# Decoder layer: query parts stored and loaded one by one, gate work in other steps, and another order in the last batch

### What does this kernel compute?

```python
# x, ctx: (32, 256, 256) f32; 16 heads of 16; one key and one value head for all query heads
x = x + attn(layernorm(x))        # q = x wq + bq, softmax(q k^T / 16) v, then wo
x = x + xattn(layernorm(x), ctx)  # a scan over the 256 positions, all 32 batches at once:
def step(r, state, qt, kt, vt):
    r = decay * r + kt * vt
    inp = (qt * r) @ Wi.T + bi
    gate = sigmoid(inp @ Wg.T + bg)
    state = tanh((gate * state + (1 - gate) * inp) @ A.T + inp @ Bm.T)
    return r, state, state @ Wo.T + bo
x = x + ffn(layernorm(x))         # int8 by one scale of the whole tensor
```

### Which lines change?

- Each query part has a store and a signal of its own; the loads of the high part are issued as soon as its store has landed, those of the other parts after theirs.
- TensorE and ScalarE turn the weights ahead of slot 2 instead of slot 3.
- Of GATE, the product with Wg moves from step 10 to 12, its tanh from 11 to 13, the product with Bm from 13 to 14, VectorE's blend from 13 to 14 and its scaled gate from 14 to 15. The five key steps of VectorE end in step 9 instead of 10; one copy of ScalarE is made in step 9 instead of 10.
- In the last batches: blend and gate of the last but one are made in the next slot, behind the gating product of the last batch; the last batch's scan comes in steps 11 and 13 instead of 7, behind the residual sum and the moments; the drive rows of the first two chunks are loaded early for 31 batches, and the last batch's come straight from its tile.
- The first step of the recurrence, whose state is zero, has no products with the state.

```diff
-def slots(eng, body, weights=lambda: None, ahead=3):
+def slots(eng, body, weights=lambda: None, ahead=2):
...
+            def store_q(r, part, signal):
+                sp.dma_start(q_dram[r, part].rearrange("(m p) q -> p m q", p=P), qpart[:, part])\
+                  .then_inc(V(signal), 16)
+
+            def load_q(r, part):
+                for i, n in enumerate(Q_PART):
+                    if n == part:
+                        sp.dma_start(qx[HD * i:HD * (i + 1), r],
+                                     q_dram[r, part].rearrange("(h d) q -> d h q", d=HD)).then_inc(q_loaded[r], 16)
...
-                    wait_alone(sp, (V("q_low"), s.count(QKV, 1, 1)), (q_loaded[r], s.ring_count(QKV, 96) - 96))
-                    sp.dma_start(q_dram[r].rearrange("a (m p) q -> p (a m) q", p=P),
-                                 qpart[:, :, :, :].rearrange("p a m q -> p (a m) q")).then_inc(V("q_stored"), 16)
-                    wait_alone(sp, (V("q_stored"), s.count(QKV, 16, 16)),
+                    sp.wait_ge(V("q_high"), s.count(QKV, 1, 1))
+                    wait(sp, q_loaded[r], s.ring_count(QKV, 96) - 96)
+                    store_q(r, 0, "high_stored")
+                    wait_alone(sp, (V("high_stored"), s.count(QKV, 16, 16)),
                                (V("scores_ready"), s.count(QKV, STEPS, -3 * STEPS)))
-                    for i, part in enumerate(Q_PART):
-                        sp.dma_start(qx[HD * i:HD * (i + 1), r],
-                                     q_dram[r, part].rearrange("(h d) q -> d h q", d=HD)).then_inc(q_loaded[r], 16)
+                    load_q(r, 0)
+                    sp.wait_ge(V("q_mid"), s.count(QKV, 1, 1))
+                    store_q(r, 1, "mid_stored")
+                    sp.wait_ge(V("q_low"), s.count(QKV, 1, 1))
+                    store_q(r, 2, "low_stored")
+                    sp.wait_ge(V("mid_stored"), s.count(QKV, 16, 16))
+                    load_q(r, 1)
+                    sp.wait_ge(V("low_stored"), s.count(QKV, 16, 16))
+                    load_q(r, 2)
...
+                    sp.wait_ge(V("drive_ready"), B)
+                    for c in range(2):
+                        sp.dma_start(dblk[B - 1:P:B, c], drive[4 * c:4 * c + 4, 0, :]).then_inc(dblk_loaded[c], 16)
                     store_drive(s)
...
-                    if step == 10 and s.active(GATE):
+                    if step == 12 and s.active(GATE):
                         pe.wait_ge(V("inp_ready"), s.count(GATE, 2, 2))
                         bank_free(pe, D0_ORDER, s, 2)
                         dense(dbank[0], WgT, inp, V("d_gate"))
...
-                    if s.active(GATE) and step == (7 if last else 13):
+                    if s.active(GATE) and step == (7 if last else 14):
...
+                        if s.batch(GATE) == B - 1:
+
+                            blend(s.before())
+                            scale_gate(s.before())
...
-                    if step == 7 and s.batch(TAIL) == B - 1:
-                        for k in range(KD):
-                            scan(s, TAIL, k)
+                    if step in (11, 13) and s.batch(TAIL) == B - 1:
+                        scan(s, TAIL, step // 13)
...
+                    if c == 0 and q == 0:
+                        continue
```

More of the change, by code:

```diff
@@ L239, in bass_decoder_layer @@
             ln1_stats ln1_moments ln1_eps ln1_rstd xhat_ready xhatT_ready
-            q_biased q_high q_res q_mid q_low q_stored k_steps v_ready
+            q_biased q_high q_res q_mid q_low high_stored mid_stored low_stored k_steps v_ready
             max_scores max_taken max_row scores_ready probs_ready pv_ready pv_copied sums_inv heads_ready
@@ L243, in bass_decoder_layer @@
             csq_ready r_ready gated inp_ready th_ready gate_ready mixed mix_stored early_mix last_mixed late_mix drive_ready drive_stored kv_copied w8_cast
-            a_scaled a_parts state_zero gates_ready drive_turned u_high u_full u_low step_summed state_ready state_sorted rows_ready
+            a_scaled a_parts gates_ready drive_turned u_high u_full u_low step_summed state_ready state_sorted rows_ready
             x3_ready ln3_stats ln3_moments ln3_eps ln3_rstd xn3_ready amax_ready
@@ L352, in body @@
                     pl.wait_ge(V("q_res"), s.count(QKV, 1, 1))
+                    wait(pl, V("low_stored"), s.count(QKV, 16, 0))
                     pl.tensor_tensor(qpart[:, 2], qres[:, :, :], qpart[:, 1], ALU.subtract).then_inc(V("q_low"), 1)
@@ L497, in body @@
                 if s.batch(GATE) == B - 1:
+                    sp.wait_ge(V("drive_stored"), 16 * (B - 1))
+                    sp.wait_ge(V("t_ctx"), B)
+                    for c in range(2):
+                        for t in range(4):
+                            sp.dma_start(dblk[B * t:B * t + B - 1, c], drive_dram[4 * c + t, 0:B - 1, :])\
+                              .then_inc(dblk_loaded[c], 16)
                     sp.wait_ge(V("mix_stored"), 16 * (B - 1))
@@ L527, in load_drive @@
             def load_drive(n, c):
-                wait(sp, V("drive_turned"), n * 4 + (c - 1))
+                if 4 * n + c < 2:
+                    return
+                sp.wait_ge(V("drive_turned"), n * 4 + (c - 1))
                 sp.dma_start(dblk[:, c % 2], drive_dram[bass.ds(n * 16 + 4 * c, 4), :, :].rearrange("t b d -> (t b) d"))\
@@ L617, in body @@
             def body(s):
-                last = s.batch(GATE) == B - 1
+                last, nearly = s.batch(GATE) == B - 1, s.batch(GATE) == B - 2
                 for step in range(STEPS):
@@ L676, in body @@
                         turn4(attn, V("t_attn"))
[L677 to L680, removed]
                     if step == 7 and s.active(TAIL):
@@ L692, in body @@
                         ins.then_inc(V("d_wo"), 1)
+                    if s.active(GATE) and step == (8 if nearly else 6):
+                        pe.wait_ge(V("gated"), s.count(GATE, 1, 1))
+                        bank_free(pe, D1_ORDER, s, 1)
+                        dense(dbank[1], WiT, rT, V("d_inp"))
                     if step == 10 and s.active(QKV):
@@ L735, in turn_drive @@
                 if m == 0:
-                    pe.wait_ge(dblk_loaded[c % 2], 16 * (c // 2 + 1))
+                    pe.wait_ge(dblk_loaded[c % 2], 16 * (c // 2 + 5))
                 ins = pe.matmul(cbank[c % 3][:, m * P:(m + 1) * P], dblk[:, c % 2, m * P:(m + 1) * P], ident[:, :],
@@ L749, in mix_product @@
                 t = 4 * (c % HALF)
-                pe.matmul(cbank[c % 3][:, m * P:(m + 1) * P].rearrange("p (t b) -> p t b", b=B),
-                          AT[:, k, m * P:(m + 1) * P], mix_half[c // HALF][:, k, :, t:t + 4].rearrange("p b t -> p t b"),
-                          start=False, stop=False, skip_group_check=True)
+                ins = pe.matmul(cbank[c % 3][:, m * P:(m + 1) * P].rearrange("p (t b) -> p t b", b=B),
+                                AT[:, k, m * P:(m + 1) * P],
+                                mix_half[c // HALF][:, k, :, t:t + 4].rearrange("p b t -> p t b"),
+                                start=False, stop=False, skip_group_check=True)
+                if c == 0 and m == KD - 1 and k == KD - 1:
+                    ins.then_inc(V("step_summed"), 1)
             def fill_chunk(c, piece):
@@ L763, in step16 @@
                     acc = cbank[c % 3][:, 0:KD * P].rearrange("p (m t b) -> p m t b", m=KD, b=B)[:, :, q4, :]
-                    if not (last and i == 3):
+                    if c == 0:
+                        for piece in ((), (0, 1), (2,), (3,))[q4]:
+                            fill_chunk(c + 1, piece)
+                    elif not (last and i == 3):
                         fill_chunk(c + 1, q4)
@@ L768, in step16 @@
                         rows_quarter(n, i - 2, q4)
-                    pe.wait_ge(V("u_high"), n * 16 + (q + 1))
+                    if c == 0 and q == 0:
+                        continue
+                    pe.wait_ge(V("u_high"), n * 16 + q)
                     for rhs, ws in ((uh, 3), (ul, 2)):
@@ L773, in step16 @@
                             if rhs is ul:
-                                pe.wait_ge(V("u_low"), n * 32 + (2 * q + k + 1))
+                                pe.wait_ge(V("u_low"), n * 32 + (2 * q + k - 1))
                             for w in range(ws):
@@ L893, in body @@
                         act.wait_ge(V("q_biased"), s.count(QKV, 2, 2))
-                        wait(act, V("q_stored"), s.count(QKV, 16, 0))
+                        wait(act, V("high_stored"), s.count(QKV, 16, 0))
                         copy(qpart[:, 0], qf[:, :, :], "q_high")
@@ L904, in body @@
                         copy(attnT[:, :, :].rearrange("p k q -> p (k q)"), tbank[:, :], "attnT_ready")
[L905 to L911, removed]
                     if step == 11 and s.active(QKV):
@@ L916, in body @@
                              tbank[:, 0:KD * P].rearrange("p (k n) -> p k n", k=KD)[:, :, MROW:MROW + HD], "v_ready")
```

(53 more changed lines are left out.)

### Where does the old version spend its time?

The page is one execution under the profiler, slowest core; times in us unless marked ns, Lnnn a source line. Parts: engine busy times, 40 slices in busy tenths (PEclk is TensorE's granted clock), DMA queues, the critical chain, the costliest instruction groups (busy, mean ns, idle before and its releaser), DMA issues.

```text
span 1287.9 us, 33055 instructions
## 1 busy us (share of the span) xinstructions
PE 1183.4 (92%) x12537; PEld 925.5 (72%) x12537; DVE 948.4 (74%) x3143; ACT 643.6 (50%) x1481; POOL 324.0 (25%) x497
## 2 busy tenths in 40 slices
PE   2767999999999999999999999886999999999978
PEld 1434666667667666666776676565899999999968
DVE  2765778877788687778878877743688878888878
ACT  1234556556556565656666666562333333333346
POOL 1212332233223232323322232223011111111161
PEclk7778999999999999999999999998999999999989
DMA  7364546655665466557547546235332111111115
GB/s 132 54 88 81 103 94 107 128 104 100 111 132 92 100 110 122 103 107 114 125 100 115 131 96 106 89 95 154 97 105 88 52 52 56 56 52 52 51 59 205
DMA packets 177554, 126.19 MB, mean 98 GB/s; under 512 B 15862, under 2 KB 173302, under 8 KB 177398
## 3 DMA queue, kind: packets, MB, share of 16 engines
q1 hardware_dynamic: 175408, 123.98, 45.4%
q10 hardware_dynamic: 1990, 0.12, 0.1%
HBM read 77.65 MB, written 46.14 MB: 96 GB/s over the span
## 4 chain that ended last, share of the span: by engine, by line
PE 70%; DMA 12%; DVE 10%; issue 3%; SPq 3%; POOL 1%; ACT 1%; ACTq 0%; DVEq 0%; POOLq 0%
PE bank L591 11%; PE bank L777 10%; PE bank L750 9%; PE bank L605 8%; DMA pool<-q_parts 8%; PE bank L640 6%; PE bank L628 5%; PE bank L728 4%; DMA q_parts<-late 4%; PE bank L583 4%; DVE late L1077 4%; PE bank L690 3%; SPq L479 2%; PE bank L670 2%; PE bank L737 2%
## 5 line engine op out<-in xcount | busy, mean ns | idle before, releaser
L1077 DVE TENSOR_REDUCE late<-bank 128x2 f32<-128x512 f32 x512 | 346.2, 684 | 196.8 <-PE bank L640 194.2
L834 ACT ACTIVATE pool<-bank 128x512 f32<-128x512 f32 x512 | 299.9, 602 | 301.4 <-PE bank L628 301.4
L640 PE MATMUL bank<-late,pool 96*128 96x256 bf16 x1024 | 201.5, 279 | 60.9 <-DMA pool<-q_parts 42.2
L640 PEld LDWEIGHTS bank<-late,pool 96*128 96x128 bf16 x1024 | 95.7, 99 | 158.9 <-DMA pool<-q_parts 56.3
L628 PE MATMUL bank<-pool,late 97*128 97x512 bf16 x512 | 196.1, 385 | 4.7 <-ACT pool L834 1.2
L834 ACT ACTIVATE xres<-bank 128x64 f32<-128x64 f32 x256 | 57.1, 223 | 218.5 <-PE bank L777 218.5
L331 POOL TENSOR_SCALAR ln<-ln 128x2 f32<-128x2 f32 x64 | 14.3, 223 | 466.7 <-DVE ln L1022 466.7
L605 PE MATMUL bank<-pool,late 128*32 128x256 f32 x2048 | 129.8, 396 | 1.0 <-ACT pool L834 1.0
L777 PE MATMUL bank<-uh,Apart 128*128 128x32 f16 x3072 | 117.9, 177 | 1.3 <-DVE uh L1180 1.0
L834 ACT ACTIVATE late<-bank 128x512 f32<-128x512 f32 (+1 forms) x192 | 101.4, 528 | 32.7 <-PE bank L583 16.2
L1180 DVE TENSOR_TENSOR uh<-attn,xres 128x64 f16<-128x64 f32 x256 | 57.8, 226 | 68.2 <-ACT xres L834 66.4
(11 more groups left out here) (128 smaller groups left out, 2261.6 us busy)
## 6 DMA issues: line engine op xcount, KB each, us to landing
pool<-q_parts SPq DMA_DIRECT2D x192, 128.0 KB, 5.0
q_parts<-late SPq DMA_DIRECT2D x32, 384.0 KB, 2.7
xin<-in_x_dram SPq DMA_DIRECT2D x32, 256.0 KB, 6.6
xres<-in_x_dram SPq DMA_DIRECT2D x32, 256.0 KB, 3.0
cin<-in_ctx_dram SPq DMA_DIRECT2D x32, 256.0 KB, 3.3
x_rows<-xres SPq DMA_DIRECT2D x32, 256.0 KB, 2.2
mix_parts<-mix SPq DMA_DIRECT2D x32, 256.0 KB, 2.6
drive_rows<-late SPq DMA_DIRECT2D x32, 256.0 KB, 3.4
```

The source lines that it names most:

```text
L640: ins = pe.matmul(mbank[step % 2][:, e * S:(e + 1) * S], qx[0:MROW, r, h + e, m * P:(m + 1) * P], kb[0:MROW, r, :], start=True, stop=True)
L834: act.activation(dst, src, func, **kw).then_inc(V(signal), 1)
L1077: dve.tensor_reduce(mx[:, s.ring(MAXES, 2), H * m + h:H * m + h + 2], mbank[step % 2][:, :].rearrange("p (e q) -> p e q", e=2), AX_X, ALU. ...
```

### What were the times without the change?

| | before |
|---|---|
| time, median of three | 1291.07 us |
| the profiled execution: its time, its span | 1289.67 us, 1287.9 us |
| busy: TensorE, its weight loads, VectorE | 92%, 72%, 74% |
| busy: ScalarE, GpSimd | 50%, 25% |
| 20 to 115 us: TensorE busy, granted clock | 62.46 of 95 us, 0.72 |
| 115 to 545 us: TensorE busy, granted clock | 405.09 of 430 us, 0.98 |
| 545 to 750 us: TensorE busy, granted clock | 200.78 of 205 us, 1.00 |
| 895 to 1220 us: TensorE busy, granted clock | 321.48 of 325 us, 0.99 |

### What happened to the run time?

New time over old: 0.9635, so faster.

The changed kernel takes 1243.41 us, median of four runs (1240.23 to 1245.95), beside 1290.41 us of the kernel before on the same chip: a ratio of 0.9635, 95% interval 0.9612 to 0.9658, or 47 us. The forecast was 1257 us between 1243 and 1273: the time lies just inside the lower end, and 14 us under the likeliest value.

A forecast was written before the change was run, and what follows sets the result against it. TensorE was taken to bound the slots, losing mostly waits for query parts, and to be busy throughout the recurrence. Early landings 8, later slots 14, weight turning 6 and end 6 made 34 us: 1257 us, between 1243 and 1273.

The forecast's parts named there:

- The query parts: In the slots: the high part starts about 3 us sooner, so the last landing comes only 2 to 3 us earlier.
- the 14.5 us of waits after the first 130 us: TensorE's later waits for query parts, eleven of at most 2.1 us; the change was to remove most of them.
- The fear that late stores stand behind the loads of the high part: Rival: last part lands 1 us later in some 28 slots, about 1306 us; chance of slower 0.03.
- the slots after the start: Later slots: most of 14.5 us of waits and the low clock go, less new VectorE waits; 14 us together.
- less some new waits for VectorE: In the later slots: an unsized deduction for new waits, already inside the 14 us term.
- The clock: Later slots: the low granted clock behind the gaps, 0.98 instead of 1.00 over 430 us, goes; within the 14 us.
- The start: Early slots: 8 us from earlier landings, about 2 us in each of four waits, and 6 us from turning the weights.
- turning the weights inside the wait of 13.8 us: Early slots: the turning, 5.35 us on the chain, moves into a wait for query parts; 6 us with its last copy.
- The end: After the slots: blend and gate off the chain, direct drive, scan moved, recurrence one step lighter; 6 us gain.
- the drive no longer goes through DRAM: At the end: the 2.23 us load and the half microsecond ahead of it go; part of the 6 us.

### Why the prediction came out as it did

**Main cause.** The time fell by 47 us because a slot had two bounds above TensorE's own work of 23.7 us, and the change lifts both. The slots that waited for their query parts took up to 26.7 us. The others took about 24.6 us, because TensorE had three steps at a stretch at the slot's end with only short products, and ScalarE and VectorE, with normalisation, blend and scaled gate among VectorE's maxima around these steps, did not empty the banks of scores and maxima in time. A slot takes the longest of these three. With the single store put back alone the kernel took 1292.81 us, as before the change (1292.36 us on that chip); with the gate work put back in its old steps alone it took 1269.15 us, in slots of 24.6 us; with both changed it takes 1243.41 us, in slots of 23.7 us. The two losses, 49 and 26 us, add up to more than the gain, as they must where each part alone leaves the other bound standing.

**The query parts, step right, size short.** The forecast said that the stores and loads of single parts would bring the last landing 2 to 3 us forward and remove most of the 14.5 us of waits after the first 130 us. The landing came at least 4 us forward: before, in a slot that began at 382.5 us, TensorE's wait for it ended at 407.0, 24.5 us later; after, in a slot that began at 374.8, the last load was issued at 390.9 and loads of that group took 3.3 to 4.4 us, so it came at most 20.5 us later. That is 3 us ahead of need, and no such wait is left in 130 to 740 us. The first store began 8.0 us into the slot instead of 12.3, earlier by 4.3 us where the forecast had about 3. The fear that late stores stand behind the loads of the high part had substance: in that slot the high part's store landed 1.8 us after its issue, the two behind its loads 4.0 and 3.4 us after theirs. But this cost less than the early start gave.

**The gate work, the step that failed.** The forecast gave the slots after the start 14 us, out of the waits and the clock, "less some new waits for VectorE"; it named no gain from the moved gate work, which appears in it at most in those new waits. The slots gave 40.3 us (32.3 and 8.0). The rows to see it by were in the trace before: in 586 to 758 us there was almost no wait for query parts (0.8 us) and still slots of 24.6 us, with TensorE idle for 3.6 of 172.1 us. Both bounds lay close together there: with the single store put back alone these slots took 24.0 to 24.7 us, with the gate steps put back alone 24.6 us. Where a slot's 0.9 us lie is seen in the starts of TensorE's short pieces, behind the product with Bm; before and then after (start, length, engine, line):

```profile
634.06 0.38 PE L640 MATMUL bank<-late,pool 96*128 96x256 bf16 x2
634.56 0.38 PE L628 MATMUL bank<-pool,late 97*128 97x512 bf16 x1
635.28 0.38 PE L640 MATMUL bank<-late,pool 96*128 96x256 bf16 x2 [0.34 <-DVE late L1077]
```

```profile
587.47 0.38 PE L668 MATMUL bank<-late,pool 96*128 96x256 bf16 x2
587.69 0.38 PE L656 MATMUL bank<-pool,late 97*128 97x512 bf16 x1
587.91 0.38 PE L668 MATMUL bank<-late,pool 96*128 96x256 bf16 x2
```

After, each piece begins 0.22 us behind the one ahead of it. Before, in the third step in a row that holds only short pieces, the score product begins 0.50 us behind (ScalarE had begun to empty that bank at 633.82 and takes 0.60 us) and the maxima 0.72 us behind, released by VectorE; the maxima of the next step lose another 0.10 us. That is 0.28, 0.50 and 0.10 us, together the 0.9 us of the slot. The kernel with the old gate steps put back shows the same distances. Little of it is on record as idle: a piece counts as busy for 0.38 us, although the next can begin after 0.22, so the stop of 0.50 us is listed with 0.34 and that of 0.28 us not at all. The busy time of a slot fell from 24.07 to 23.63 us for the same products at the same granted clock of 1.00, while the mean length of a recorded matmul stayed (272, 382 and 379 ns for maxima, scores and long products).

**The clock.** The forecast counted the low clock behind each wait, rightly. In the first 17 of these slots the granted clock was 0.98 and rose to 1.00, and the same matmuls fell from 415.3 to 402.3 us of busy time, beside 19.3 us less idle time. Not all of these 13.0 us are the clock's: where the clock was 1.00 before and after, a slot's busy time still fell by 0.44 us, and 17 times that is 7.5 us, which leaves an estimated 5 to 6 us for the clock. With the single store back the granted clock was 0.96 (114 to 540 us). "TensorE: Matmul & The Clock Gate" of the Trainium skill (section "What's actually happening") says that the throttled state is the default and that activity releases it; the trace agrees, with 0.50 (1.2 of 2.4 GHz) in 843.5 to 849.2 us, after TensorE had stopped at 838.5, and 1.00 while it was at work.

**The start: the sum right, one term wrong.** Forecast were 14 us, 8 of them from earlier landings and 6 from turning the weights inside the wait of 13.8 us. The trace shows 12.4 us. But with the weights turned one slot later again the kernel took 1243.35 us, and the trace had lost 0.9 us by the sixth transposition: the turning is worth 1 us at most. The early slots are bound by the way of the query parts, and it takes up what TensorE does beside it. An operation of 5.35 us on the chain was counted as 5.35 us of time, while a path just as long lay beside it.

**The end: the wrong sign.** Forecast were 6 us of gain; from the last transposed batch to the first product of the recurrence it takes 3.9 us longer, and the recurrence and the rest give back 0.7 us. The new way of the drive is the loss. The forecast had it that the drive no longer goes through DRAM; that holds only for the last batch, and the rows of the other 31 still come from there. With the old loading alone put back the kernel took 1237.26 us, 6.1 us less, and TensorE's wait fell from 10.9 to 5.3 us. The forecast counted the 2.23 us load that goes, and not the eight loads of 31 rows that come: they took 6.02 us to issue, moved 23 GB/s, and stood ahead of the small transfers of the last batch. "DMA: Bandwidth & Descriptors" of the Trainium skill (section "Why a DMA increments its semaphore by 16 and not by 1") says that a transfer is spread over the largest number of engines up to 16 that divides the slowest dimension of both its sides, which for 31 rows is one engine. The trace agrees: a busy share of 0.07, about one of sixteen engines, beside 0.29 as soon as other transfers join. That the row count is the cause was not tried by itself; the run shows only that the whole new way of the drive costs 6 us; without it the end would have gained an estimated 3 us (6.1 less the 3.2 lost).

So the total came within 14 us, and within the range by less than 1 us, with some luck, since the terms did not come out: the slots gave 26 us more than forecast (40.3 against 14), the end 9 us less (a loss of 3.2 against a gain of 6), and the start 2 us less.

### What carries over to other kernels?

Where a loop has several bounds close together, price each by itself and take the longest: the gain of a change is not the wait it removes but the distance to the next bound, and two changes can be worth more together than the sum of each alone. Here, with all else changed, the moved gate work alone was worth nothing (1292.81 us against 1292.36), the split alone 23 us (1269.15), and both 47 us. Where an engine fills two banks in turn, look for places where it has several short steps at a stretch, and put a long piece of its work between them. Look at a stretch in which the suspected wait is absent (here the late slots, 24.6 us with almost no wait for query parts): what the loop still takes above the busy engine's own work is another cause. An operation on the chain of waits is worth its length only if no path as long runs beside it.

### What did the runs show of the hardware?

A store of 128 KB landed 3.3 us after its issue (median), while one of 384 KB had taken 2.7 us: behind other transfers a third of the bytes can take longer, as in the slot where the store ahead of the loads took 1.8 us and the two behind them 4.0 and 3.4 us. Eight transfers of 31 rows of 1 KB moved 23 GB/s at a busy share of 0.07, where the slots moved 117 GB/s at 0.56, and the later of them took up to 1.38 us each to issue, beside 0.3 to 0.45 us for most others. A short matmul of 0.38 us on record let the next begin 0.22 us after it, so that a stop of TensorE of 0.28 us left no wait on the list.
